# Turning gathered rows by DMA instead of TensorE in the 256-row expert blocks

## The edit

In the last stage the rows are turned by `dma_start_transpose` from `xg` to `xT`, issued by SyncE, one transfer for each 128 gathered rows. The 512-row stage keeps its own code. SyncE issues the two transfers for the next block after the reloads of `w1`; TensorE and GpSimd wait for their semaphores.

```diff
-        tr = ps(f"{stage}_tr", [P, 2, HT, P], F16)
...
-        turned, x_there = sem(f"{stage}_turned"), sem(f"{stage}_x_there")
+        turned = [sem(f"{stage}_turned{c}") for c in range(BLOCK // P)]
...
+            def turn(b, c):
+
+                sp.wait_ge(x_in[c], b * 16 + 16)
+                settle(sp, sp_passed)
+                sp.dma_start_transpose(xT[:, :, :, c * P:(c + 1) * P].rearrange("p a t s -> p (a t) s"),
+                                       xg[:, c, :]).then_inc(turned[c], 16)
+
...
             load_w1(0, e)
             for c in range(TT):
-                sp.wait_ge(x_in[c], 16)
+                turn(0, c)
             for j in range(1, FT):
                 load_w1(j, e)
...
                     for j in range(FT):
                         sp.wait_ge(y1_there, i * FT + (j + 1))
                         load_w1(j, e)
+                    for c in range(TT):
+                        turn(i + 1, c)
...
                 if more(i):
                     pool.wait_ge(idx_x_in, i * 16 + 32)
-                    pool.wait_ge(turned, i * GR + GR)
+                    for c in range(TT):
+                        pool.wait_ge(turned[c], i * 16 + 16)
...
-        def turn(pe, b, g):
-
-            c, part = g // 2, g % 2
-            pe.wait_ge(x_in[c], b * 16 + 16)
-            at_least(pe, x_there, b * GR + (g - 1))
-            for t in range(HT):
-                last = pe.transpose(tr[:, g % 2, t, :], xg[:, c, part * H + t * P:part * H + (t + 1) * P],
-                                    ident16[:, :])
-            last.then_inc(turned, 1)
-
...
-            for g in range(GR):
-                turn(pe, 0, g)
 
             def one(i):
-                pe.wait_ge(x_there, i * GR + GR)
+                for c in range(TT):
+                    pe.wait_ge(turned[c], i * 16 + 16)
...
                 for g in range(GR):
-                    if more(i):
-                        turn(pe, i + 1, g)
...
-            def turn_out(b, g):
-                c, part = g // 2, g % 2
-                dve.wait_ge(turned, b * GR + (g + 1))
-                dve.tensor_copy(xT[:, part, :, c * P:(c + 1) * P], tr[:, g % 2, :, :]).then_inc(x_there, 1)
-
-            for g in range(GR):
-                turn_out(0, g)
-
...
-                    if more(i):
-                        turn_out(i + 1, g)
```

More of the change, by code:

```diff
@@ L1731, in run_experts @@
         idx_y_in = sem(f"{stage}_idx_y_in")
-        passed = sem(f"{stage}_passed")
+        passed, sp_passed = sem(f"{stage}_passed"), sem(f"{stage}_sp_passed")
         cleared = sem(f"{stage}_cleared")
-        turned, x_there = sem(f"{stage}_turned"), sem(f"{stage}_x_there")
+        turned = [sem(f"{stage}_turned{c}") for c in range(BLOCK // P)]
         y1_there = sem(f"{stage}_y1_there")
```

## What the kernel has to compute

```python
def _moe(x, router_w, w1, w2):
    xf = x.reshape(-1, h)                      # 16384 tokens of H = 1024
    logits = xf @ router_w.T
    topk_vals, topk_idx = jax.lax.top_k(logits, K)       # K = 2 of E = 8
    topk_w = jax.nn.softmax(topk_vals, axis=-1)
    ...                                        # sort the pairs by expert
    y1 = jax.lax.ragged_dot(x_sorted, jnp.swapaxes(w1, 1, 2), counts)
    gate, up = jnp.split(y1, 2, axis=-1)       # I = 704 each
    y_act = jax.nn.silu(gate) * up
    y2 = jax.lax.ragged_dot(y_act, jnp.swapaxes(w2, 1, 2), counts)
    ...                                        # weight, and add the two of each token
x = x + attention(layernorm(x), ctx_512, ctx_512)
x = x + _moe(layernorm(x), router_w, w1, w2)
```

## The kernel as it stood

| | |
|---|---|
| time, median of 3 runs | 9311.87 us (9307.5 to 9312.05) |
| profiled execution, span | 9311.8 us |
| TensorE busy in the span | 8502.3 us (91%) |
| last stage, from 8140 us to the end | 1172 us |
| in it: TensorE, VectorE, ScalarE busy | 1123.9, 265.4, 133.3 us |
| in it: mean share of the 16 DMA engines, rate | 63%, 233 GB/s |
| in it: granted TensorE clock | 0.99 |

### Profiler output for the unedited kernel

How to read it: one execution, slowest core, us unless ns; L and a number is a source line. 1 busy time by engine, 2 the same in 40 slices (tenths; PEclk the granted TensorE clock), 3 DMA queues, 4 the chain that set the end, 5 groups by cost and what they waited for, 6 DMA issues and landing times. The chain is left out here.

```text
span 9311.8 us, 218433 instructions
## 1 busy us (share of the span) xinstructions
PE 8502.3 (91%) x75588; PEld 5017.4 (54%) x75588; DVE 6132.6 (66%) x12065; ACT 4563.2 (49%) x7066; POOL 3794.3 (41%) x4974
## 2 busy tenths in 40 slices
PE   4465679999999999999999999999999999899999
PEld 3333345555555555555555555555555555477777
DVE  7889987766777677677777766777776775222222
ACT  3476665555555555555555555555555554111111
POOL 0056654444444444444444444444444444111111
PEclk8666679999999999999999999999999999999999
DMA  9952125444444554444445444444444444466665
GB/s 365 345 192 105 60 96 149 146 144 136 145 140 138 147 148 144 144 137 145 139 142 148 142 145 134 150 136 140 148 146 144 145 132 145 141 239 243 244 243 189
DMA packets 477436, 1504.27 MB, mean 162 GB/s; under 512 B 94856, under 2 KB 115336, under 8 KB 476304
## 3 DMA queue, kind: packets, MB, share of 16 engines
q1 hardware_dynamic: 383280, 1203.45, 37.5%
q0 software_dynamic: 93152, 287.65, 12.6%
HBM read 1103.63 MB, written 407.16 MB: 162 GB/s over the span
## 5 line engine op out<-in xcount | busy, mean ns | idle before, releaser
L872 PE MATMUL e_y<-e_xt,e_w 128*128 128x512 f16 x14520 | 3524.7, 380 | 0.0
L1191 POOL TENSOR_TENSOR a_pl<-a_p,a_ph 128x512 f16<-128x512 f32 x1024 | 1288.0, 1259 | 2647.8 <-ACT a_ph L965 2647.2
L964 ACT ACTIVATE a_p<-a_sc,a_escale 128x512 f32<-128x512 f32 x1882 | 1296.8, 689 | 2080.9 <-PE a_sc L705 2008.4
L872 PEld LDWEIGHTS e_y<-e_xt,e_w 128*128 128x128 f16 x14520 | 1374.7, 98 | 1373.2 <-issue 20.7
L1357 DVE TENSOR_REDUCE a_nmax<-a_mx 128x2 f32<-128x512 f32 x2048 | 1402.5, 686 | 1049.6 <-PE a_mx L722 1038.5
L898 PE MATMUL e_y<-e_w,e_yt 128*128 128x512 f16 x7480 | 1863.7, 379 | 14.8 <-DVE e_yt L1520 14.8
L965 ACT ACTIVATE a_ph<-a_sc,a_escale 128x512 f16<-128x512 f32 x1882 | 1287.6, 684 | 0.0
L722 PE MATMUL a_mx<-a_ks,a_qs 96*128 96x256 f16 x4096 | 844.2, 290 | 247.1 <-DVE a_nmax L1357 245.9
L898 PEld LDWEIGHTS e_y<-e_w,e_yt 128*128 128x128 f16 x7480 | 698.7, 97 | 678.6 <-DVE e_yt L1520 39.9
L705 PE MATMUL a_sc<-a_qs,a_ks 128*128 128x512 f16 x1882 | 742.4, 394 | 99.0 <-ACT a_ph L965 69.1
L1371 DVE COPY a_qs<-a_tr 64x1024 f16<-64x1024 f16 (+1 forms) x1024 | 702.6, 686 | 174.8 <-issue 64.7
(11 more groups left out here) (211 smaller groups left out, 11208.5 us busy)
## 6 DMA issues: line engine op xcount, KB each, us to landing
e_w<-w_parts SPq DMA_DIRECT2D x935, 512.0 KB, 3.3
h_w<-w_parts SPq DMA_DIRECT2D x425, 512.0 KB, 6.6
w_parts<-w_parts SPq DMA_DIRECT2D x136, 512.0 KB, 4.8
a_x<-in_x SPq DMA_DIRECT2D x64, 1024.0 KB, 5.0
a_xres<-in_x SPq DMA_DIRECT2D x64, 1024.0 KB, 9.1
out<-a_xres SPq DMA_DIRECT2D x64, 1024.0 KB, 7.6
xn_parts<-a_xhl SPq DMA_DIRECT2D x64, 1024.0 KB, 11.0
xn_parts<-e_xg SPq DMA_DIRECT2D x56, 1024.0 KB, 13.5
```

The lines of the kernel that those rows point to most:

```text
L872: last = pe.matmul(Y[:, bank, :], w1r[:, t % RING, h, pw, :], xT[:, px, h, :], start=r == 0, stop=r == 3 * HT - 1)
L964: act.activation(PF[:, q, :], src, ACT.Exp, scale=escale[:, sp_:sp_ + 1])
L1191: pool.tensor_tensor(PL[:, kv % 2, q // 2, q % 2, :], PF[:, q, :], PH[:, kv % 2, q // 2, q % 2, :], ALU.subtract).then_inc(n["p_low"], 1)
```

## Expected

TensorE was taken to set the last stage's pace, with the turns ending late: 3.2 us a block, 24 times 76 us, plus some 20 us once at the first block, gave 9408 us, predicted as 9410, range 9272 to 9900.

## On the chip

The edit hardly moved the run time (-0.41%).

The changed kernel took 9270.51 us (median of 4 runs, 9266.38 to 9277.97) against 9311.75 us before (median of 4 runs): a ratio of 0.9959, 95% interval 0.9945 to 0.9973. It is 41 us faster. The forecast was 9410 us and slower. The profiled execution is the longest of the four, 9277.97 us (span 9276.2 us).

A forecast was written before the change was run, and what follows sets the result against it.

The forecast's parts named there:

- TensorE sets the pace: In the last stage's steady blocks TensorE is busy nearly throughout; its only wait is 1.35 us a block for VectorE's product.
- four groups of transposes a block are worth at most 43 us: On TensorE, between second products, each removed group costs 0.45 us, 1.8 us a block, over 24 turns inside the loop.
- VectorE's copies were hidden: In the last stage VectorE's copies, 28 of 0.68 us in 350 us, were off the path, so removing them gains nothing.
- break even at 17.9 us: Between blocks, two turns may take 14.7 us of second products, 1.35 of existing wait and 1.8 saved before they cost time.
- 3 us of it latency: Of the two turns' break-even time between blocks, some 3 us was taken as latency.
- A turn takes 9 us: One 512 KB turn in SyncE's queue was priced at 9 us, midway between a price by bytes and one by pieces.
- 1.5 us by bytes: Lower price of one 512 KB turn, charged by its bytes: some 1.5 us.
- 17 us by pieces: Upper price of one turn: 2048 pieces of 256 bytes at 135 ns each over 16 engines, 17 us; kernel about 9800.
- the prediction's own sum: Between blocks, latency 3 plus two turns' 18 less 14.7 us is 6.3 us late; less 1.35 and 1.8, 3.2 a block.
- The first block loses some 20 us: At the last stage's start the first block's turns stand ahead of its weights, costing some 20 us once.
- the prediction's other sum: Sum for turns hidden behind the second products: 43 us gained less about 8 at the first block, 9277 us.
- The strongest way to the other side: Turns run at the byte rate, wholly hidden behind the last stage's second products: 9277 us; faster was given 0.35.

## Looking back

### Why the prediction was wrong

The main cause of the outcome: the transposes on TensorE were worth 4 x 0.45 = 1.8 us in each of 24 blocks, and the transfers that replaced them land before they are needed, so nearly all of it stays. With the transposes alone put back on TensorE, turning a constant while the DMA still turns the rows, the kernel took 9316.9 us, against 9311.95 before the change and 9270.5 after. In the steady blocks after the change no wait of TensorE ends with a turn.

- *TensorE sets the pace, and four groups of transposes a block are worth at most 43 us.* Right. The time of a block fell from 46.81 to 45.10 us, 41 us in 24 blocks.
- *VectorE's copies were hidden.* Right, as far as the runs show. With the copies alone put back the kernel took 9275.65 us, its ratio to before 0.9957 (0.9940 to 0.9973) beside 0.9959 (0.9945 to 0.9973), and in the block looked at VectorE still idled 2.32 us after the last copy, until TensorE released the next addition.
- *The turns have 14.7 us of second products and break even at 17.9 us, 3 us of it latency.* The account was sound in kind. The 3 us stood without a row; the rows after the change give 0.7 us to the first issue and 4.9 - 3.0 = 1.9 us from the end of the last issue to its landing, 2.6 together. Two turns land about 8.6 us after the last first product (estimated from their issue and landing times). With two further turns a block, into a spare buffer and ahead of the real ones, the four took 16.1 us and the kernel 9289 us: still faster than before, but 19 us slower than with two, as against the changed kernel the room is only 14.7 + 1.3 = 16.0 us. With six further turns the eight took 28.4 us and the kernel 9619 us.
- *A turn takes 9 us, the middle between 1.5 us by bytes and 17 us by pieces.* This step failed. The engines' time for a turn is 3.3 us, and each further turn in the queue cost 3.1 us. The 17 us came from charging a piece of 256 bytes the 135 ns that the queue's packets took in the mean, at 3.1 KB each; a turn's packets took 25 ns. By bytes it would have been 135 x 256 / 3100 = 11 ns. So here a piece cost about twice its bytes, and not a packet's whole price; the middle of two bounds eleven times apart stood for a measurement that the trace didn't have. With 3.1 us in place of 9 the prediction's own sum is 3 + 6.2 = 9.2 us, wholly inside 14.7, and leaves the full 43 us less the first block.
- *The first block loses some 20 us* (8 in the prediction's other sum). Too much, and no row stood behind either. From the first gather's issue to the first group of 144 products it took 33.1 us before (8116.56 to 8149.66) and 36.6 after (8117.42 to 8154.04): 3.5 us. With that and 3.1 us a turn the sum is 9312 - 43 + 3.5 = 9272 us.
- *The strongest way to the other side: the turns run at the byte rate and hide, 9277 us.* They hid, and the kernel took 9270.5 us, though a turn took twice the 1.5 us that its bytes alone gave; faster was given a chance of 0.35.

The Trainium skill, "Advanced Engine Details and Errata", section "X-Bar Transpose (TRN2)", expects 350 to 400 GB/s of a transposing DMA, which for 512 KB would be an estimated 1.3 to 1.5 us. The Trainium skill, "DMA: Bandwidth & Descriptors", section "Latency and other measured facts", has 261 GB/s where the middle dimension isn't contiguous, an estimated 2.0 us. Both lie far below the 9 us that the prediction took, but the runs here are slower than either: 512 KB in 3.1 us, 169 GB/s, beside the kernel's other traffic, and that decides.

### What to carry to other kernels

Before pricing work that moves to another engine, find the stretch in which its result isn't needed yet, and ask what rate would fill it: here 1 MB in 14.7 us, which the transfers did in an estimated 9. A mean time of large packets isn't the price of a small piece. And when work is moved off the engine that sets the pace, its time there is the gain, as long as the new path ends inside the stretch with room for its spread.

### What the runs showed of the hardware

- Turning 128 x 2048 f16 values from SBUF to SBUF by DMA took 3.1 to 3.3 us of all 16 engines, in 2080 packets of some 25 ns, while the hardware queue before the change, almost all weight loads by its bytes, took 135 ns for a packet of 3.1 KB in the mean.
- Issuing one turn holds SyncE's queue for a median of 2.97 us (1.78 to 4.46), against a median of 0.33 us for a plain load of 512 KB; what SyncE issues next waits that long.
- With eight turns a block TensorE waited some 14 us ahead of each block. Behind such a wait its granted clock was 0.50, the 1.2 GHz level, in 8850.5:8852.5, and 1.00, the 2.4 GHz level, in 8854.5:8856.5, and 264 first products took 30.3 to 31.8 us in place of 29.0. So a wait cost more than its length; this run paid about 2 us a block on top of 13.7.
